# Loops written out as straight code, and all tile owners in registers, in a routed mixture-of-experts kernel

## The chip, the cores and the metric

The kernel runs on one core of a Trainium2 chip. The metric is the device time of one execution in microseconds (us); less is better. The engines are named as the profile names them: PE is TensorE's matmul array and PEld its weight load, DVE is VectorE, ACT is ScalarE, POOL is GpSimd, SP is SyncE. A "q" behind a name (PEldq, SPq) is that engine's instruction queue: register, branch, semaphore and DMA-issuing work, which the profile doesn't count as busy time.

## What is computed

The input `x` is 2 x 1024 rows of 256 numbers. A small decoder makes a 256 x 256 weight and a bias for each of the two batches from a conditioning vector; the rows go through this layer and then through a mixture of 8 experts, of which each row takes two, and a shared expert. The result is added to `x`.

```python
# condition layer
U = (mu @ W_dec + b_dec).reshape(B, IN_DIM + 1, K)
param = jnp.einsum('bik,kj->bij', U, V)
out = jnp.einsum('bsd,bde->bse', x, param[:, :-1, :]) + param[:, -1, :][:, None, :]
# experts, on x = out
logits = jnp.einsum('btd,ed->bte', x, gate_w)
_, idx = jax.lax.top_k(logits + lb_bias, 2)
w = jax.nn.sigmoid(jnp.take_along_axis(logits, idx, axis=-1))
w = w / (jnp.sum(w, axis=-1, keepdims=True) + 1e-06)
hidden = jnp.square(jax.nn.relu(jnp.einsum('nd,ehd->neh', xf, w1)))
expert_out = jnp.einsum('neh,edh->ned', hidden, w2)
moe_out = jnp.einsum('ned,ne->nd', expert_out, we)       # we: w at the chosen experts
sh = jnp.square(jax.nn.relu(jnp.einsum('btd,hd->bth', x, cfc)))
shared = jnp.einsum('bth,dh->btd', sh, cproj)
return x_in + moe_out + shared
```

## The kernel before

The 2048 rows are handled in two halves (g = 0 and 1) of 1024. Routing on DVE and PE sorts the rows of a half by expert into 23 tiles of 128 rows (GT = 23), so there are 46 tiles (NT = 46), of which each belongs to one expert, its **owner**. DVE writes the 23 owners of a half as integers into the row `owner` (`owners(g)`, line 973) and raises `owners_ready`. The owners of both halves are on hand early: those of the second are written during pair 3.

The tiles are worked off in 23 **pairs** of two (NQ = 23). For a pair q the engines do this:

- POOL fetches the rows of both tiles with two gathers (line 407) into a ring of three buffers (RING = 3); the gather for pair q waits until the transposes of pair q - 3 are done. From pair 16 on it also issues one gather of finished expert rows for each pair (`gather_y`, line 389), the first of which waits for the write of pair 11's result.
- PE, in `tile_pair` (line 660): first layer of pair q (24 weight loads and matmuls through line 432 to 434), four transposes of the rows of pair q + 1 (line 607), second layer of pair q - 1, four transposes of the hidden values of pair q (line 639). Where the weights of an expert lie in SBUF depends on the owner, so each of these matmuls has an address that PE's queue works out from a register.
- ACT and DVE between them: relu and square (lines 752, 1002), splitting of values in two halves for the matmuls (lines 804, 1099; 810, 1105), the copy of the result (line 816). SP writes the result to DRAM (line 339).

PE's queue is in order. In pair 0 `counts(1)` and in pair 7 `tokens(1)` (line 536), the routing of the second half, follow the pair. After pair 22 come the remaining chunks of the shared expert, POOL's last 16 gathers, the weighted sums and the writes of the result.

**Loops.** On PE, ACT and DVE the first 8 pairs (HEAD = 8) are straight code, the next 12 are a loop of 2 turns with 6 pairs each (TURN = 6, LOOPS = 2), the last 3 (TAIL) straight code again. On SP the writes run in loops of three (`write_all`, line 342), with the last two outside. In a loop the numbers that semaphores are waited for are worked out in registers.

**Owners in registers.** PE has 16 registers for owners (line 650). `load_experts` (line 654) fills them from the row `owner` with one instruction: 16 owners from word 0 before pair 0, and 14 from word 14 in pair 7, 14 from word 26 in pair 13 and 14 from word 38 in pair 19. The three later loads stand in `tile_pair` between the second layer of pair q - 1 and the transposes of line 639. `owner` is 12 words longer than the owners need, since the last load reads over their end; a memset (line 1024) clears that part at the beginning.

Of the kernel before, what the change touches and what calls it, by code (L numbers as in the profile page):

```python
# [24 lines left out]
I32 = mybir.dt.int32  # L25
# [7 lines left out]
E, H = 8, 256  # L33
MU, RANK = 128, 30
KD = D // P
CH = 512
NC = N // CH
CT = CH // P
G = 2
GN = N // G  # L40
GJ = GN // P
GC = NC // G

GT = (2 * GN + E * (P - 1)) // P
NT = G * GT
NQ = NT // 2
RING = 3
# [3 lines left out]
MUZ = 2 * LANE - 1  # L51
ORING = 4
GAP = 1
TURN = 2 * RING
EW = KD * H + KD * D
BIG = 3.0e38

# [12 lines left out]
def build_moe(nc, mu, small, small16, wdec, xT, xrows, experts, out):  # L70
# [7 lines left out]
    with ExitStack() as ctx:  # L78
        def sb(name, shape, dt=F32):
            return ctx.enter_context(nc.sbuf_tensor(name, shape, dt))  # L80
# [55 lines left out]
        oh_lane = sb("oh_lane", [P, 2 * GJ, P], F16)  # L136
        owner_cmp = sb("owner_cmp", [1, GT, E])
        owner_f = sb("owner_f", [1, GT])
        owner = sb("owner", [1, NT + 2 * TURN], I32)
        token_of = sb("token_of", [P, NT], I32)  # L140
        slot_i = sb("slot_i", [P, G, 2, GJ], I32)
        gate_s = sb("gate_s", [P, G, GJ * E])
# [129 lines left out]
        LAST = NQ - 1  # L272
        COUNTS_AT, TOKENS_AT = 0, 7
        HEAD = 2 + 2 * RING
        LOOPS = (NQ - HEAD - 1) // TURN
        TAIL = range(HEAD + TURN * LOOPS, NQ)
        BOUNDARY = (GT - 1) // 2
        assert GAP == 1

# [4 lines left out]
            if by_dve:  # L284
                engine.wait_ge(w_lo_dve, by_dve)

        assert GT % 2 == 1 and 0 < len(TAIL) <= TURN and 0 < LOOPS and NT % 2 == 0 and GJ * 2 * 256 == NC * KD * CH

        def for_pairs(engine, body):


            for q in range(HEAD):
                body(q, q % RING, q // RING)
            with engine.Fori(0, LOOPS) as i:
                for q0 in range(HEAD, HEAD + TURN):
                    body(TURN * i + q0, q0 % RING, TURN // RING * i + q0 // RING)
            for q in TAIL:
                body(q, q % RING, q // RING)

        def is_first(q):  # L300
# [2 lines left out]
        def is_last(q):  # L303
            return isinstance(q, int) and q == LAST
# [4 lines left out]
        @block.sync  # L309
        def _(sp):  # L310
            sp.dma_start(mu_sb[:, :], mu).then_inc(mu_loaded, 16)
            for n in range(WG):
                g = WG - 1 - n
                lo, hi = g * WK * (D + 1), min((g + 1) * WK, RANK) * (D + 1)
                sp.dma_start(wreg[:, lo:hi], wdec[:, lo:hi]).then_inc(wdec_loaded[n], 16)  # L315
                if n == 3:
                    sp.dma_start(pack[:, :], small).then_inc(small_loaded, 16)
                    sp.dma_start(pack16[:, :], small16).then_inc(small_loaded, 16)
            for c in range(NC):
                sp.dma_start(xo[:, c, :, :], xT[c]).then_inc(x_loaded[c], 16)  # L320
            for n in range(E + 1):
                if n < STAGE:

                    first = (N // P * D + (STAGE - 1 - n) * EW) // (WK * (D + 1))
                    sp.wait_ge(decoded, WG - first)
                else:
                    sp.wait_ge(w_hi, n - STAGE + 1)
                    wait_w_lo(sp, n - STAGE)
                e = (n + E) % (E + 1)
                sp.dma_start(stage[n % STAGE], experts[e]).then_inc(stage_loaded[n % STAGE], 16)  # L330
            sp.wait_ge(decoded, WG)
            sp.dma_start(acc[:, 0:CT * GAP, :], xrows_v[:, 0:CT * GAP, :]).then_inc(xrows_loaded[0], 16)
            sp.wait_ge(xt_done, RING)
            sp.dma_start(acc[:, CT * GAP:, :], xrows_v[:, CT * GAP:, :]).then_inc(xrows_loaded[1], 16)

            def write_y(g, q, r, n, written=None):

                sp.wait_ge(y_copied, n)
                sp.dma_start(y_v[g][bass.ds(q - g * BOUNDARY, 1)].rearrange("a p t d -> p (a t) d"),
                             y_sb[:, r, :, :]).then_inc(y_written[r] if written is None else written, 16)  # L340

            def write_all(g, first, end):
                loops = (end - first) // RING
                with sp.Fori(0, loops) as i:
                    for u in range(RING):
                        write_y(g, RING * i + (first + u), (first + u) % RING, RING * i + (first + u + 1))
                for q in range(first + RING * loops, end):
                    write_y(g, q, q % RING, q + 1)

            write_all(0, 0, BOUNDARY)  # L350
            write_y(1, BOUNDARY, BOUNDARY % RING, BOUNDARY + 1, edge_written)
            sp.wait_ge(edge_written, 16)
            write_y(0, BOUNDARY, BOUNDARY % RING, BOUNDARY + 1)
            write_all(1, BOUNDARY + 1, NQ)
            for g in range(G):
                for j in range(GJ):
                    sp.wait_ge(out_ready, g * GJ + j + 1)
                    t0 = (g * GJ + j) * P
                    sp.dma_start(out[t0:t0 + P, :], fin(g, j, 1)).then_inc(out_written, 16)
            sp.wait_ge(out_written, 16 * G * GJ)  # L360
# [64 lines left out]
        def _(pe):  # L425
# [221 lines left out]
            transpose_x(0, 1)  # L647
            shared_second(0, [0])

            owner_regs = [pe.alloc_register(f"owner{n}") for n in range(2 * HEAD)]  # L650

            def load_experts(first, pairs):

                pe.reg_load(owner_regs[0:2 * pairs], owner[0:1, bass.ds(2 * first, 2 * pairs)])

            def expert_values(n):

                return [pe.snap(r, min_val=0, max_val=E - 1) for r in owner_regs[2 * n:2 * n + 2]]

            def tile_pair(q, slot, turn, now, before, ahead=None, load=None):  # L660

                first_layer(now, q)
                if not is_last(q):
                    transpose_x((slot + 1) % RING, turn + (slot + 1) // RING + 1)
                if not is_first(q):
                    second_layer(before, q - 1)
                if is_first(q):
                    shared_second(0, [1])
                if load is not None:
                    load_experts(load, TURN + 1)  # L670
                coming = None if ahead is None else expert_values(ahead)
                transpose_h(q)
                return coming

            pe.wait_ge(owners_ready, 1)
            load_experts(0, HEAD)
            now, before = expert_values(0), None
            for q in range(HEAD):
                if q == HEAD - 1:
                    pe.wait_ge(owners_ready, G)  # L680
                coming = tile_pair(q, q % RING, q // RING, now, before,
                                   ahead=None if q == HEAD - 1 else q + 1,
                                   load=HEAD - 1 if q == HEAD - 1 else None)
                now, before = coming, now
                if q == COUNTS_AT:
                    counts(1)
                if q == TOKENS_AT:
                    tokens(1)
            with pe.Fori(0, LOOPS) as i:
                before, now = expert_values(0), expert_values(1)  # L690
                for u in range(TURN):
                    q0 = HEAD + u
                    coming = tile_pair(TURN * i + q0, q0 % RING, TURN // RING * i + q0 // RING, now, before,
                                       ahead=None if u == TURN - 1 else u + 2,
                                       load=TURN * i + q0 if u == TURN - 1 else None)
                    now, before = coming, now
            before, now = expert_values(0), expert_values(1)
            for u, q in enumerate(TAIL):
                coming = tile_pair(q, q % RING, q // RING, now, before, ahead=None if is_last(q) else u + 2)
                now, before = coming, now  # L700
            shared_first(GAP, [0])
            second_layer(before, LAST)
            shared_first(GAP, [1])
# [162 lines left out]
        def _(dve):  # L866
# [4 lines left out]
            def step(ins):  # L871

                ins.then_inc(route_step, 1)
                steps[0] += 1
                dve.wait_ge(route_step, steps[0])
# [145 lines left out]

            dve.wait_ge(small_loaded, 32)
            step(nc.vector.memset(scan[:, :, :], 0.0))
            step(nc.vector.memset(owner[:, NT:], 0))
            dve.wait_ge(gate_hi, 1)
            tt(gate_hl[:, :, :, 1], col("gate").rearrange("p (k e) -> p k e", e=E),
               gate_hl[:, :, :, 0].bitcast(F32), ALU.subtract).then_inc(gate_lo, 1)
# [81 lines left out]
            def tile_pair(q, slot, turn):  # L1109
                if is_first(q):  # L1110
                    square(z_ps, UNITS, UNITS, sh_lo)
                else:
                    square(z_ps, q + UNITS, q, htr_done)
                if not is_last(q):
                    split_xs(q + 2)
                if isinstance(q, int) and q < HEAD:
                    route_beside(q, 0)
                split_ht(q + 1)
                if isinstance(q, int) and q < HEAD:
                    route_beside(q, 1)  # L1120
# [105 lines left out]
```

## Time and profile before

| | us |
|---|---|
| median of 3 runs | 208.54 |
| lowest and highest run | 207.72 and 208.62 |
| span of the profiled execution, first to last instruction | 203.6 |
| median less span | 4.9 |

The profile is one execution; its own time isn't given apart from its span.

| engine | busy us | share of the span |
|---|---|---|
| PE | 158.8 | 78% |
| PEld | 143.1 | 70% |
| DVE | 125.0 | 61% |
| ACT | 100.0 | 49% |
| POOL | 95.9 | 47% |

The profile has several views. The page gives busy times and the chain of work that ended last: from the last instruction back to what released it, step by step. The same chain can be read in order of time. "Issue" in it is time in which the engine waited for nothing that the profile shows. The view by source line gives the instructions of a line, those of the queues too, with their durations. The view by stretches gives busy times, granted clock of PE (1.00 is 2.4 GHz, 0.50 is 1.2 GHz) and DMA traffic between two points in time.

### The profile page before, as it was taken

How to read it: one execution, taken by the hardware profiler on the slowest of the kernel's cores; microseconds unless marked ns; L12 is line 12 of the kernel's file. 1: busy time of each engine (PE TensorE's matmuls, PEld its weight loads, DVE VectorE, ACT ScalarE, POOL GpSimd, SP SyncE). 2: the span in 40 equal slices, each digit the busy share in tenths (PEclk: the TensorE clock that was granted, in tenths of full speed). 3: DMA queues.
4: the chain of work that ended last, by engine and by line, in shares of the span. 5: the costliest groups of instructions: out<-in, count | busy, mean ns of one | idle time of the engine just before them, and what ended most of it. 6: DMA issues, size and time to landing. Idle time of an engine off the chain costs nothing.

```text
span 203.6 us, 3851 instructions
## 1 busy us (share of the span) xinstructions
PE 158.8 (78%) x1210; PEld 143.1 (70%) x1211; DVE 125.0 (61%) x261; ACT 100.0 (49%) x173; POOL 95.9 (47%) x90
## 2 busy tenths in 40 slices
PE   1888999607895999999499993999975999997000
PEld 0326888606584999999399993999975997896000
DVE  0005799998985788977265652255641445899641
ACT  2005987522425545565256553365551649949330
POOL 0000582980437654553154540777777600378750
PEclk9999999555978799999999999699996999999855
DMA  5999533785107639644515444256665422354852
GB/s 167 413 412 407 230 101 110 237 245 183 55 4 243 170 97 356 220 126 115 148 50 158 136 147 161 75 159 183 172 155 170 151 76 81 103 155 115 247 144 89
DMA packets 20303, 34.44 MB, mean 169 GB/s; under 512 B 2560, under 2 KB 14976, under 8 KB 20288
## 3 DMA queue, kind: packets, MB, share of 16 engines
q1 hardware_dynamic: 14368, 21.91, 31.0%
q0 software_dynamic: 3744, 10.23, 19.5%
q10 hardware_dynamic: 2176, 2.10, 3.0%
q8 instruction: 9, 0.15, 0.3%
q14 instruction: 6, 0.05, 0.1%
HBM read 23.74 MB, written 10.49 MB: 168 GB/s over the span
## 4 chain that ended last, share of the span: by engine, by line
PE 47%; DVE 15%; DMA 12%; issue 11%; POOL 8%; SPq 3%; ACT 2%; POOLq 1%; ACTq 0%; DVEq 0%
PE bank L432 12%; PE bank L433 11%; PE bank L434 11%; DMA x_then_o<-xT_dram 7%; POOL wdec_region L389 7%; PE bank L639 5%; PE bank L607 5%; DVE xo_lo L890 3%; DMA wdec_region<-cond_rows,token_of 2%; SPq L315 2%; DMA scratch<-expert_rows,slot_i 2%; DMA expert_rows<-wdec_region 2%; PE bank L536 1%; DVE score L897 1%; DVE oh_lane L964 1%
## 5 line engine op out<-in xcount | busy, mean ns | idle before, releaser
L407 POOL DMA_INDIRECT wdec_region<-cond_rows,token_of x46 | 43.7, 949 | 38.4 <-PE bank L607 18.2
L432 PE MATMUL bank<-w_hl,pair_hl 128*128 (+1 forms) x192 | 59.0, 307 | 0.6 <-DVE wdec_region L1019 0.3
L433 PE MATMUL bank<-w_hl,pair_hl 128*128 (+1 forms) x192 | 55.0, 286 | 0.0
L434 PE MATMUL bank<-w_hl,pair_hl 128*128 (+1 forms) x192 | 54.7, 285 | 0.0
L432 PEld LDWEIGHTS bank<-w_hl,pair_hl 128*128 128x128 f32 x192 | 37.5, 195 | 1.7 <-issue 1.4
L433 PEld LDWEIGHTS bank<-w_hl,pair_hl 128*128 128x128 f32 x192 | 37.5, 195 | 0.0
L434 PEld LDWEIGHTS bank<-w_hl,pair_hl 128*128 128x128 f32 x192 | 37.3, 194 | 0.0
L1105 DVE TENSOR_TENSOR pair_hl<-bank,pair_hl 128x512 fp32r<-128x512 f32 x23 | 15.9, 692 | 29.8 <-ACT pair_hl L810 29.8
L1002 DVE SCALAR_TENSOR_TENSOR scratch<-bank,scratch 128x512 f32<-128x512 f32 x29 | 20.0, 691 | 16.7 <-ACT scratch L752 16.4
L752 ACT ACTIVATE scratch<-bank 128x512 f32<-128x512 f32 x29 | 17.3, 598 | 22.3 <-PE bank L434 22.2
L374 POOL TENSOR_TENSOR w_hl<-wdec_region,w_hl 128x1024 fp32r<-128x1024 f32 x7 | 17.6, 2528 | 11.5 <-ACT w_hl L721 11.5
L389 POOL DMA_INDIRECT wdec_region<-expert_rows,slot_i x14 | 14.6, 1043 | 17.7 <-DMA expert_rows<-wdec_region 13.7
L639 PE MATMUL bank<-pack,scratch 128*128 128x128 f32 x92 | 14.9, 287 | 9.9 <-issue 9.9
L816 ACT ACTIVATE wdec_region<-bank 128x512 f32<-128x512 f32 x23 | 13.8, 598 | 17.4 <-PE bank L434 17.4
L389 POOL DMA_INDIRECT x_then_o<-expert_rows,slot_i x16 | 15.1, 946 | 10.4 <-DMA expert_rows<-wdec_region 5.9
L810 ACT ACTIVATE pair_hl<-bank 128x512 fp32r<-128x512 f32 x23 | 13.7, 594 | 11.9 <-PE bank L639 11.9
L639 PEld LDWEIGHTS bank<-pack,scratch 128*128 128x128 f32 x92 | 11.0, 146 | 10.5 <-issue 10.5
L1099 DVE TENSOR_TENSOR pair_hl<-bank,pair_hl 128x256 fp32r<-128x256 f32 x46 | 17.2, 415 | 1.2 <-ACT pair_hl L804 1.2
L607 PE MATMUL bank<-pack,wdec_region 128*128 128x128 f32 x92 | 13.8, 273 | 1.7 <-DMA wdec_region<-cond_rows,token_of 1.7
L448 PE MATMUL bank<-wdec_region,mu_sb 128*32 128x257 f32 x120 | 10.6, 496 | 5.7 <-DMA wdec_region<-wdec_dram 5.7
L804 ACT ACTIVATE pair_hl<-bank 128x512 fp32r<-128x512 f32 x23 | 13.6, 593 | 1.6 <-PE bank L607 1.6
L367 POOL TENSOR_TENSOR xo_lo<-x_then_o,xo_hi 128x1024 fp32r<-128x1024 f32 x1 | 2.6, 2552 | 22.2 <-ACT xo_hi L716 22.2
(115 smaller groups left out, 294.1 us busy)
## 6 DMA issues: line engine op xcount, KB each, us to landing
expert_rows<-wdec_region SPq DMA_DIRECT2D x24, 256.0 KB, 2.9
wdec_region<-experts_dram SPq DMA_DIRECT2D x9, 512.0 KB, 4.7
wdec_region<-wdec_dram SPq DMA_DIRECT2D x7, 514.0 KB, 7.0
x_then_o<-xT_dram SPq DMA_DIRECT2D x4, 512.0 KB, 12.5
cond_rows<-scratch ACTq DMA_DIRECT2D x8, 256.0 KB, 3.1
wdec_region<-xrows_dram SPq DMA_DIRECT2D x1, 1536.0 KB, 7.7
out_dram<-x_then_o SPq DMA_DIRECT2D x8, 128.0 KB, 2.8
out_dram<-wdec_region SPq DMA_DIRECT2D x7, 128.0 KB, 3.1
```

The costliest lines, as they stand in the source:

```text
L374: nc.gpsimd.tensor_tensor(w_hl[:, e, 1, :], stage[n % STAGE], w_hl[:, e, 0, :].bitcast(F32), ALU.subtract).then_inc(w_lo, 1)
L389: nc.gpsimd.indirect_dma_start(out=fin(g, j, c), out_offset=None, in_=y_dram[g], in_offset=bass.IndirectOffsetOnAxis(ap=slot_i[:, g, c, j: ...
L407: nc.gpsimd.indirect_dma_start(out=xs[:, q % RING, t, :], out_offset=None, in_=rows_dram[g], in_offset=bass.IndirectOffsetOnAxis(ap=token_ ...
L432: mm(dst, s_hi, m_hi, start=(n == 0), stop=False)
L433: mm(dst, s_hi, m_lo, start=False, stop=False)
L434: last = mm(dst, s_lo, m_hi, start=False, stop=(n == len(terms) - 1))
L607: last = nc.tensor.transpose(x_ps[:, (t * KD + k) * P:(t * KD + k + 1) * P], xs[:, r, t, k * P:(k + 1) * P], ident)
L639: last = nc.tensor.transpose(ht_ps[:, (t * KD + k) * P:(t * KD + k + 1) * P], hid[:, t * H + k * P:t * H + (k + 1) * P], ident)
L752: copy(relus[buf], ps[:, :], ACT.Relu).then_inc(relu_done, 1)
L1002: stt(hids[buf], ps[:, :], 0.0, relus[buf], ALU.max, ALU.mult).then_inc(squared, 1)
L1099: tt(xs_hl[:, 1, t, :, :].rearrange("p k n -> p (k n)"), x_ps[:, t * KD * P:(t + 1) * KD * P], xs_hl[:, 0, t, :, :].rearrange("p k n -> p ...
L1105: tt(ht_hl[:, 1, :, :, :].rearrange("p t k n -> p (t k n)"), ht_ps[:, :], ht_hl[:, 0, :, :, :].rearrange("p t k n -> p (t k n)").bitcast(F ...
```

## The change

All loops on PE, ACT, DVE and SP become straight code over the 23 pairs (on SP: over the writes). PE gets 46 registers for owners; 23 are loaded from word 0 before pair 0, and 23 from word 23 in pair 7, at the place where the load of that pair was. The two loads in the loop, the 12 spare words of `owner` and their memset go. Which owner a pair uses, the order of the matmuls and all waits between engines stay; numbers that were worked out in registers become constants.

```diff
-TURN = 2 * RING
...
-        owner = sb("owner", [1, NT + 2 * TURN], I32)
+        owner = sb("owner", [1, NT], I32)
...
+        LOAD_AT = HEAD - 1
...
         def for_pairs(engine, body):
-            for q in range(HEAD):
-                body(q, q % RING, q // RING)
-            with engine.Fori(0, LOOPS) as i:
-                for q0 in range(HEAD, HEAD + TURN):
-                    body(TURN * i + q0, q0 % RING, TURN // RING * i + q0 // RING)
-            for q in TAIL:
+            for q in range(NQ):
                 body(q, q % RING, q // RING)
...
             def write_all(g, first, end):
-                loops = (end - first) // RING
-                with sp.Fori(0, loops) as i:
-                    for u in range(RING):
-                        write_y(g, RING * i + (first + u), (first + u) % RING, RING * i + (first + u + 1))
-                for q in range(first + RING * loops, end):
+                for q in range(first, end):
                     write_y(g, q, q % RING, q + 1)
...
-            owner_regs = [pe.alloc_register(f"owner{n}") for n in range(2 * HEAD)]
-            def load_experts(first, pairs):
-                pe.reg_load(owner_regs[0:2 * pairs], owner[0:1, bass.ds(2 * first, 2 * pairs)])
+            owner_regs = [pe.alloc_register(f"owner{n}") for n in range(NT)]
+            def load_experts(g):
+                pe.wait_ge(owners_ready, g + 1)
+                pe.reg_load(owner_regs[g * GT:(g + 1) * GT], owner[0:1, g * GT:(g + 1) * GT])
...
-                if load is not None:
-                    load_experts(load, TURN + 1)
-                coming = None if ahead is None else expert_values(ahead)
+                if q == LOAD_AT:
+                    load_experts(1)
+                coming = None if is_last(q) else expert_values(q + 1)
                 transpose_h(q)
                 return coming
-            pe.wait_ge(owners_ready, 1)
-            load_experts(0, HEAD)
+            load_experts(0)
             now, before = expert_values(0), None
-            for q in range(HEAD):
-                if q == HEAD - 1:
-                    pe.wait_ge(owners_ready, G)
...
+            for q in range(NQ):
+                coming = tile_pair(q, q % RING, q // RING, now, before)
                 now, before = coming, now
...
-            with pe.Fori(0, LOOPS) as i:
-                before, now = expert_values(0), expert_values(1)
-                for u in range(TURN):
-                    q0 = HEAD + u
-                    coming = tile_pair(TURN * i + q0, q0 % RING, TURN // RING * i + q0 // RING, now, before,
-                                       ahead=None if u == TURN - 1 else u + 2,
-                                       load=TURN * i + q0 if u == TURN - 1 else None)
-                    now, before = coming, now
...
-            step(nc.vector.memset(owner[:, NT:], 0))
```

## Rows read from the trace of the kernel before

**Rows 1.** The page: share of the chain that ended last, by engine.

```profile
PE 47%; DVE 15%; DMA 12%; issue 11%; POOL 8%; SPq 3%; ACT 2%; POOLq 1%; ACTq 0%; DVEq 0%
```

**Rows 2.** Chain in order of time (start, us, what): transposes of two loop pairs.

```profile
130.90 0.44 PE bank L607 x4
...
134.61 0.44 PE bank L607 x4
```

**Rows 3.** The same chain around pairs 7, 13 and 19.

```profile
96.16 0.44 PE bank L607 x4
...
98.01 2.98 issue
...
101.62 0.39 PE bank L536 x16
...
103.53 0.44 PE bank L607 x4
...
122.14 0.44 PE bank L607 x4
...
123.98 3.48 issue
...
149.58 0.44 PE bank L607 x4
...
151.43 3.46 issue
...
158.24 0.44 PE bank L607 x4
```

**Rows 4.** Line 654, one load each: ns min/median/max, first and last start.

```profile
L654 PEldq TENSOR_LOAD <-owner x1: 1561/1561/1561, 64.9 to 64.9; - x1
...
L654 PEldq TENSOR_LOAD <-owner x1: 3726/3726/3726, 97.2 to 97.2; - x1
...
L654 PEldq TENSOR_LOAD <-owner x1: 4019/4019/4019, 123.3 to 123.3; - x1
...
L654 PEldq TENSOR_LOAD <-owner x1: 4022/4022/4022, 150.7 to 150.7; - x1
```

**Rows 5.** Stretches: us, busy of PE, PEld, DVE, ACT, POOL, clock, DMA share, GB/s.

```profile
64.90:66.50 1.60, 1.60 (x13) 1.60 (x11) 0.51 (x2) 1.09 (x2) 1.29 (x2) 0.70 0.81 260
...
97.20:100.90 3.70, 0.81 (x7) 0.61 (x6) 1.15 (x4) 0.68 (x2) 0.62 (x1) 1.00 0.57 176
101.60:103.40 1.80, 1.80 (x30) 1.80 (x27) 1.04 (x5) 0.60 (x1) 0.06 (x1) 1.00 0.00 0
...
127.50:130.30 2.80, 2.80 (x13) 2.68 (x14) 0.69 (x1) 0.60 (x1) 2.19 (x3) 0.50 0.24 64
```

**Rows 6.** Timeline of PE (start, us, line): last shared matmul, first of pair 0.

```profile
67.06 0.41 PE L434 MATMUL bank<-w_hl,sh_hl 128*128 128x256 f32 x1
67.28 0.41 PE L432 MATMUL bank<-w_hl,pair_hl 128*128 x1
```

**Rows 7.** Timeline of POOL: gathers of lines 407 and 389, idle time before each.

```profile
127.21 0.94 POOL L389 DMA_INDIRECT x_then_o<-expert_rows,slot_i  x1 [5.88 <-DMA expert_rows<-wdec_region]
...
129.70 0.94 POOL L407 DMA_INDIRECT wdec_region<-cond_rows,token_of  x1 [0.30 <-issue]
...
160.96 0.94 POOL L389 DMA_INDIRECT x_then_o<-expert_rows,slot_i  x1 [0.30 <-issue]
175.62 1.06 POOL L389 DMA_INDIRECT wdec_region<-expert_rows,slot_i  x1 [13.71 <-DMA expert_rows<-wdec_region]
```

**Rows 8.** DMA issues: gathers of line 407, count, median us to landing.

```profile
wdec_region<-cond_rows,token_of POOLq DMA_INDIRECT x46, 3.3
```

**Rows 9.** Chain in order of time: the write of pair 22.

```profile
171.76 3.11 DMA expert_rows<-wdec_region
```

**Rows 10.** PE's branch back after pair 13; code fetches, 80 to 100 us.

```profile
L689 PEldq COMPARE_BRANCH x1: 231/231/231, 127.6 to 127.6; - x1
...
q8 instruction: 2, 0.03, 0.8%
```

More of the change, by code:

```diff
@@ L274, in build_moe @@
         HEAD = 2 + 2 * RING
-        LOOPS = (NQ - HEAD - 1) // TURN
-        TAIL = range(HEAD + TURN * LOOPS, NQ)
+        LOAD_AT = HEAD - 1
         BOUNDARY = (GT - 1) // 2
@@ L285, in wait_w_lo @@
                 engine.wait_ge(w_lo_dve, by_dve)
-        assert GT % 2 == 1 and 0 < len(TAIL) <= TURN and 0 < LOOPS and NT % 2 == 0 and GJ * 2 * 256 == NC * KD * CH
+        assert GT % 2 == 1 and NT % 2 == 0 and GJ * 2 * 256 == NC * KD * CH
         def for_pairs(engine, body):
-            for q in range(HEAD):
-                body(q, q % RING, q // RING)
-            with engine.Fori(0, LOOPS) as i:
-                for q0 in range(HEAD, HEAD + TURN):
-                    body(TURN * i + q0, q0 % RING, TURN // RING * i + q0 // RING)
-            for q in TAIL:
+            for q in range(NQ):
                 body(q, q % RING, q // RING)
@@ L648, in _, with expert_values, tile_pair @@
             shared_second(0, [0])
-            owner_regs = [pe.alloc_register(f"owner{n}") for n in range(2 * HEAD)]
-            def load_experts(first, pairs):
-                pe.reg_load(owner_regs[0:2 * pairs], owner[0:1, bass.ds(2 * first, 2 * pairs)])
-            def expert_values(n):
-                return [pe.snap(r, min_val=0, max_val=E - 1) for r in owner_regs[2 * n:2 * n + 2]]
-            def tile_pair(q, slot, turn, now, before, ahead=None, load=None):
+            owner_regs = [pe.alloc_register(f"owner{n}") for n in range(NT)]
+            def load_experts(g):
+                pe.wait_ge(owners_ready, g + 1)
+                pe.reg_load(owner_regs[g * GT:(g + 1) * GT], owner[0:1, g * GT:(g + 1) * GT])
+            def expert_values(q):
+                return [pe.snap(r, min_val=0, max_val=E - 1) for r in owner_regs[2 * q:2 * q + 2]]
+            def tile_pair(q, slot, turn, now, before):
                 first_layer(now, q)
@@ L668, in tile_pair @@
                     shared_second(0, [1])
-                if load is not None:
-                    load_experts(load, TURN + 1)
-                coming = None if ahead is None else expert_values(ahead)
+                if q == LOAD_AT:
+                    load_experts(1)
+                coming = None if is_last(q) else expert_values(q + 1)
                 transpose_h(q)
                 return coming
-            pe.wait_ge(owners_ready, 1)
-            load_experts(0, HEAD)
+            load_experts(0)
             now, before = expert_values(0), None
-            for q in range(HEAD):
-                if q == HEAD - 1:
-                    pe.wait_ge(owners_ready, G)
-                coming = tile_pair(q, q % RING, q // RING, now, before,
-                                   ahead=None if q == HEAD - 1 else q + 1,
-                                   load=HEAD - 1 if q == HEAD - 1 else None)
+            for q in range(NQ):
+                coming = tile_pair(q, q % RING, q // RING, now, before)
                 now, before = coming, now
@@ L688, in _ @@
                     tokens(1)
-            with pe.Fori(0, LOOPS) as i:
-                before, now = expert_values(0), expert_values(1)
-                for u in range(TURN):
-                    q0 = HEAD + u
-                    coming = tile_pair(TURN * i + q0, q0 % RING, TURN // RING * i + q0 // RING, now, before,
-                                       ahead=None if u == TURN - 1 else u + 2,
-                                       load=TURN * i + q0 if u == TURN - 1 else None)
-                    now, before = coming, now
[L697 to L700, printed above, removed]
             shared_first(GAP, [0])
```

## The prediction

> **What bounds the kernel now.** I read the chain of work that ended last first, then the chain in order of time, then what TensorE's instruction queue did where the chain names no engine, and last the POOL queue, which would be late next.
>
> The chain by engine shows TensorE (PE) with the largest share and "issue", time in which no engine was waited for, with 11% [rows 1]. In order of time the stretch from about 65 to 164 us is a row of 23 tile pairs, one after another on PE. The four transposes of line 607 come once in each pair, so the distance between two of their rows is the length of a pair: 134.61 - 130.90 = 3.71 us [rows 2]; the pairs without anything special lie between 3.65 and 3.77 us. Pairs 1 to 6 are straight code, pairs 8 to 19 are loop code, and both have this length. So the loop as such costs PE nothing from pair to pair.
>
> Three pairs are longer [rows 2, 3]. Pair 7, from 96.16 to 103.53, takes 7.37 us. Pair 13 (the last of the loop's first turn), from 122.14 to 130.90, takes 8.76 us, and pair 19 (the last of its second turn), from 149.58 to 158.24, takes 8.66 us. In each the chain has a piece of "issue", of 2.98, 3.48 and 3.46 us, ahead of the transposes of line 639. What stands in the queue there is the load of 14 owners into registers: it starts at 97.2 and lasts 3.73 us, so it ends at 100.94, and the transposes start at 100.99. The two in the loop last 4.02 us [rows 4]. PE's queue is in order, so nothing behind the load reaches the array before it ends. The load starts while about 0.8 us of matmuls are still queued, which is why 3.73 us of load show as 2.98 us of stall.
>
> **The change, part by part.**
>
> *The two loads in the loop go.* Pair 13 loses 8.76 - 3.71 = 5.05 us, pair 19 loses 8.66 - 3.71 = 4.95 us. Of the 5.05 us, 3.48 are the stall; the other 1.57 us are the clock: after it the granted clock is 0.50 for 2.8 us (1.2 GHz instead of 2.4), while after the 2.98 us stall of pair 7 it stays at 1.00 [rows 5]. Sum: **-10.0 us**.
>
> *The first load grows from 16 registers to 23.* Now it starts at 64.9, takes 1.56 us and ends at 66.47, while PE is still on the shared expert's matmuls; the last of these starts at 67.06 and the first of the pair follows at 67.28 without a gap [rows 4, 6]. So it is hidden today, by about 0.8 us. The trace has no load of 23. From below: the price of the 16, no change, 0. From above: the dearest price per register, 4.02 / 14 = 0.287 us, 6.6 us in all, exposed up to some 5 us. The four rows have two prices: 1.56 / 16 = 0.098 us for a register when the load begins at word 0 of the tile, 0.266 to 0.287 us when it begins at words 14, 26 and 38. DMA traffic doesn't explain it: the cheap load ran beside the heavier traffic, 260 against 176 GB/s [rows 5]. What else differs is where the load begins and how many registers it takes (16 against 14). The new first load begins at word 0 too, so I take the near row: 23 x 0.098 = 2.24 us, end at 67.15, the address arithmetic behind it, and the pair starts some **0.3 us** late.
>
> *The second load, in pair 7, grows from 14 to 23,* and begins at word 23. From below 3.73 us, if a load has a fixed price: 0. I take the static row of the same place: 23 x 0.266 = 6.12 us (upper end 6.6 us). It ends at 97.2 + 6.12 = 103.33; the stall is 103.38 - 98.01 = 5.37 us instead of 2.98. A stall longer than the 3.46 us ones should cost the clock as they did, 1.57 us. Pair 7 then takes 3.71 + 5.37 + 1.57 and the 0.39 us of tokens(1) (line 536), 11.04 us instead of 7.37 [rows 3]: **+3.7 us**. Nothing hides it: transpose_h(7) is queued behind it, ACT's split_ht and DVE behind that, and all later pairs.
>
> The Trainium skill ("Runtime: NRT & Kernel Launch", Instruction fetch mechanics) speaks against this part: a register load costs about 200 ns for each register, "even for bulk". By it 23 registers take 4.6 us at either place (an estimate), the first load is exposed by 2.4 us, the second adds 2.1 us, and the time would be about 203.3 us. The rows have half of that figure at the first load and a third more at the others, and I go by the rows.
>
> *What is late next: POOL.* Without the stall of pair 13, PE wants the rows of pair 17 at 133.27 on the old time (122.14 + 3 x 3.71). POOL is held until 127.21 by the first gather of expert rows, which waits for pair 11's write, and issues the second gather of pair 17 at 129.70 [rows 7]; a gather lands 3.3 us after issue in the middle [rows 8], at 133.0, and a slower one a little after PE wants it: 0 to 0.3 us. From there POOL does three gathers for a pair, 1.25 us from start to start in the 26 of them from 129.70 to 160.96, so 3.75 against 3.71 us: 5 x 0.04 = 0.2 us more. I take **+0.3 us**, with 0 and 0.6 as ends. At the end POOL is free at 161.9 us and waits till 175.62 for pair 22's write; that wait is 13.7 us and shrinks by the gain that comes after pair 7, which is 10 us at most. So POOL doesn't become the bound, and the last 32 us of the kernel move forward whole: the write of 171.76, the 16 gathers, the last sums [rows 7, 9].
>
> *Edits with one answer.* The branch back on PE takes 0.23 us while transposes are queued ahead of it: 0 [rows 10]. PE's straight code needs about two more fetches of code; two of them fell between 80 and 100 us [rows 10], in pairs of 3.70 to 3.77 us: 0, and if that cover were gone, 0.8% of 16 engines x 20 us / 2 = 1.3 us each. The loops of ACT, DVE and SP, their register arithmetic and branches lie beside PE's pairs, and SP's last writes (pairs 21, 22) are outside its loop already: 0. The memset that goes stood ahead of a wait for loads at 10 us: 0.
>
> **Sum.** -10.0 + 0.3 + 3.7 + 0.3 = -5.7 us. The profiled span is 203.6 us, so 197.9 us. The median of the runs is 208.54 us, 4.9 us above the span; I carry these 4.9 us over: **202.8 us**.
>
> **The rivals.**
>
> *B, the count decides, not where the load begins:* only the load of 16 was cheap, and 23 at word 0 cost 0.266 us each as well. The first load then ends at 71.03; the pair starts 4.0 us late, and the clock's drop lasts longer, about 0.5 us. -10.0 + 4.5 + 3.7 + 0.3 = -1.5 us: 207.0 us. For it: 14 and 23 are both no multiple of four or eight, 16 is. Against it: three of the four rows differ in the start as well, so the rows can't tell. With the upper prices it ends at 208.5, no change.
>
> *C, a load has a price for itself, not for a register:* 3.73 us stays, the first stays hidden. -10.0 + 0.3 = -9.7 us: 198.8 us. For it: the loads of 14 and 16 don't rise with the count. Against it: then the first should not be 2.4 times cheaper.
>
> *D, slower:* word 23 is less even than 14, 26 and 38, and every register of the second load needs two reads: 23 x 0.532 = 12.2 us, 6.1 us more than I took. With the first load as in B: -10.0 + 4.5 + 9.8 + 0.3 = +4.6 us: 213.1 us. Place: pair 7, which grows by the load's time less 2.4 us. With the first load as in B it decides from a second load of 7.6 us (0.33 us for a register), with the first load as forecast from 11.8 us (0.51 us). For it: the price did rise once with the start. Against it: the dynamic starts at 26 and 38 rise only from 0.266 to 0.287.
>
> *E, the 23 don't go in one instruction* and are split in 16 and 7: the first load is 1.56 + 7 x 0.266 = 3.4 us, exposed by 1.4 us: 203.9 us. It falls into the forecast's surroundings.
>
> **How the numbers follow.** Forecast with E 0.60, B 0.22, C 0.09, D 0.09. This kernel's measurement can tell about 0.5% from no change, 1.04 us: faster means below 207.5 us. Forecast, E and C are faster; B lies at that bound with 207.0 to 208.5, of which I give 0.09 to faster and 0.13 to same; D is slower. Faster 0.78, same 0.13, slower 0.09. The range reaches from C's side, 199.2, leaving out most of C, to 207.8 in the middle of B, leaving out D and B's upper end.
>
> **What would show it.** Right: two register loads instead of four, the first ending near 67.2 and the second lasting about 6 us; no "issue" piece and no clock of 0.50 in pairs 8 to 22; all of these at 3.7 us; pair 7 at about 11 us. Wrong: a gap ahead of the first pair's first matmul (B); pair 7 unchanged at 7.4 us (C) or over 16 us (D); pairs 17 to 22 above 3.8 us with PE waiting for gathers (POOL mis-sized); an "issue" piece at a place without a load (code fetch).

## The result, and the profile of the changed kernel

| | before | after |
|---|---|---|
| median of 4 runs, us | 208.18 | 201.45 |
| lowest and highest run, us | 207.72 and 208.62 | 200.54 and 203.66 |
| ratio after to before, 95% interval | | 0.9646 (0.9602 to 0.9690) |
| span of the profiled execution, us | 203.6 | 198.7 |

The changed kernel is faster by 3.5%. (The ratio goes by undisturbed runs alone, so it isn't the quotient of the medians.) The forecast was 202.8 us, with a range of 199.2 to 207.8.

On the page the chain that ended last has less PE than before and twice the POOL [rows 1]:

```profile
PE 36%; POOL 16%; DVE 15%; DMA 13%; issue 13%; SPq 2%; ACT 2%; POOLq 1%; ACTq 0%; DVEq 0%
```

PE's queue has two register loads instead of four. Line 644 is the load, 654 before; the columns are those of [rows 4]:

```profile
L644 PEldq TENSOR_LOAD <-owner x1: 2480/2480/2480, 65.4 to 65.4; - x1
...
L644 PEldq TENSOR_LOAD <-owner x1: 5901/5901/5901, 97.5 to 97.5; - x1
```

The chain in order of time (start, us, what) shows what the second load does. Line 596 is the transposes of the next pair's rows, 607 before, so the distance of two of its rows is again the length of a pair; line 628 is the transposes of the hidden values:

```profile
96.49 0.44 PE bank L596 x4
98.34 5.25 issue
103.59 1.11 PE bank L628 x4
...
107.88 0.85 PE bank L596 x4
...
112.23 0.44 PE bank L596 x4
...
127.06 0.44 PE bank L596 x4
...
129.58 2.00 DMA expert_rows<-wdec_region
131.58 0.93 POOL x_then_o L378
...
152.84 4.72 DMA wdec_region<-cond_rows,token_of
157.61 0.66 PE bank L596 x4
```

Pair 7 takes 107.88 - 96.49 = 11.39 us, of which 5.25 us are the stall behind the load, and pair 8 takes 4.35 us. From pair 9 on there is no "issue" piece at a load any more: pairs 9 to 12 take 3.71 us each in the chain, and so does pair 13 (8.76 us before [rows 3]), whose start and end stand in the timeline of PE (it puts both 0.16 us earlier than the chain):

```profile
126.90 0.60 PE L596 MATMUL bank<-pack,wdec_region 128*128 128x128 f32 x4
...
130.61 0.60 PE L596 MATMUL bank<-pack,wdec_region 128*128 128x128 f32 x4
```

From 131.58 to 152.84 the chain runs through POOL, gather after gather, and ends in a gather that takes 4.72 us to land. PE itself waits for a gather only there, for the rows of pair 22; the pairs ahead of that keep 3.70 to 3.77 us.

Stretches (columns as in [rows 5]): the first load, the second, and the time after the second:

```profile
65.40:67.90 2.50, 2.50 (x13) 2.50 (x12) 0.95 (x4) 1.25 (x3) 1.89 (x2) 0.50 0.80 236
...
97.50:103.40 5.90, 0.84 (x8) 0.64 (x6) 1.18 (x4) 0.71 (x2) 0.65 (x1) 0.91 0.37 84
103.60:106.60 3.00, 3.00 (x27) 2.94 (x28) 1.16 (x5) 0.60 (x1) 0.18 (x1) 0.50 0.00 0
106.60:109.00 2.40, 2.40 (x13) 2.40 (x13) 0.78 (x3) 0.83 (x2) 0.77 (x1) 0.50 0.24 61
109.00:110.00 1.00, 1.00 (x10) 1.00 (x10) 0.84 (x3) 0.36 (x1) 0.94 (x1) 0.93 0.04 8
```

PE works for 0.84 of the 5.9 us of the second load. After it the granted clock is 0.50 (1.2 GHz) until about 109.1, well into pair 8: PE works at that level for 5.5 us, against 2.9 us after the load of pair 13 in the kernel before (127.46 to about 130.4 [rows 5]). During the first load PE is busy all the time.

### The profile page after: what moved, and what is told of

Same layout as the page of the kernel before. It is cut to its first block, busy times and chain, and to the rows that moved or that the text cites. A ratio compares the mean times of both kernels' runs of the same rounds, so it can differ in the third digit from the quotient of the medians.

```text
span 198.7 us, 3722 instructions
## 1 busy us (share of the span) xinstructions
PE 159.2 (80%) x1210; PEld 143.7 (72%) x1210; DVE 125.4 (63%) x260; ACT 100.1 (50%) x173; POOL 96.1 (48%) x90
## 4 chain that ended last, share of the span: by engine, by line
PE 36%; POOL 16%; DVE 15%; DMA 13%; issue 13%; SPq 2%; ACT 2%; POOLq 1%; ACTq 0%; DVEq 0%
PE bank L421 9%; PE bank L423 8%; PE bank L422 8%; POOL wdec_region L378 7%; POOL wdec_region L396 6%; DMA wdec_region<-cond_rows,token_of 5%; DMA wdec_region<-wdec_dram 5%; PE bank L596 4%; PE bank L628 3%; DVE xo_lo L863 3%; POOL x_then_o L378 3%; DMA expert_rows<-wdec_region 2%; DMA scratch<-expert_rows,slot_i 2%; SPq L308 2%; PE bank L525 2%
## 5 line engine op out<-in xcount | busy, mean ns | idle before, releaser
L421 PEld LDWEIGHTS bank<-w_hl,pair_hl 128*128 128x128 f32 x192 | 36.9, 192 | 1.4 <-issue 1.3
L422 PEld LDWEIGHTS bank<-w_hl,pair_hl 128*128 128x128 f32 x192 | 37.0, 193 | 0.0
L423 PEld LDWEIGHTS bank<-w_hl,pair_hl 128*128 128x128 f32 x192 | 36.8, 192 | 0.0
L628 PE MATMUL bank<-pack,scratch 128*128 128x128 f32 x92 | 14.4, 280 | 5.3 <-issue 5.3
L596 PE MATMUL bank<-pack,wdec_region 128*128 128x128 f32 x92 | 14.9, 287 | 2.2 <-DMA wdec_region<-cond_rows,token_of 2.2
L596 PEld LDWEIGHTS bank<-pack,wdec_region 128*128 128x128 f32 x92 | 11.1, 147 | 3.0 <-issue 2.0
```

Of the source, the lines that this page charges most:

```text
L421: mm(dst, s_hi, m_hi, start=(n == 0), stop=False)
L422: mm(dst, s_hi, m_lo, start=False, stop=False)
L423: last = mm(dst, s_lo, m_hi, start=False, stop=(n == len(terms) - 1))
L596: last = nc.tensor.transpose(x_ps[:, (t * KD + k) * P:(t * KD + k + 1) * P], xs[:, r, t, k * P:(k + 1) * P], ident)
L628: last = nc.tensor.transpose(ht_ps[:, (t * KD + k) * P:(t * KD + k + 1) * P], hid[:, t * H + k * P:t * H + (k + 1) * P], ident)
```

## The experiments

All times are set against runs of the kernel before on the same chip. The line of the transposes of the next rows is 596 to 598 in the kernels made from the changed one, and 607 in those made from the one before; that of the load is 644 to 646, or 654.

**Straight code with the four loads of before.** If the loops cost something, this shows it: 16 registers from word 0, and in pairs 7, 13 and 19 14 registers from words 14, 26 and 38.

```diff
-            owner_regs = [pe.alloc_register(f"owner{n}") for n in range(NT)]
+            owner_regs = [pe.alloc_register(f"owner{n}") for n in range(2 * HEAD)]
...
-                if q == LOAD_AT:
-                    load_experts(1)
+                if q in (7, 13, 19):
+                    load_experts(q, 7)
...
```

> The changed kernel's straight code on all engines, but with the kernel before's 16 owner registers and its four loads (16 from word 0, then 14 from words 14, 26 and 38 in pairs 7, 13 and 19). Theory 'the loads are all of it': pairs 13 and 19 are long again (8.3 to 8.8 us, an issue piece of about 3.2 us, clock at 0.50 after it), the static loads last about 3.7 us instead of 4.0, and the time is that of the kernel before less at most 0.8 us: 207.4 to 208.5 us. Rival 'the loops cost something by themselves' (branch back, code that has to be fetched again, numbers worked out in registers): pairs 13 and 19 stay long but the time falls by more than 1.5 us, below 206.7 us.

Measured: 209.1 us against 208.17, ratio 1.0033 (0.9984 to 1.0083). The load in pair 13 and its stall are back in code without a loop:

```profile
L645 PEldq TENSOR_LOAD <-owner x1: 4051/4051/4051, 126.5 to 126.5; - x1
```

```profile
125.41 0.44 PE bank L596 x4
127.26 3.40 issue
...
133.52 0.85 PE bank L596 x4
```

The load takes 4.05 us (4.02 in the loop [rows 4]). The pair takes 8.11 us and pair 14 behind it, into which the half clock reaches here, 4.48 us; together they are about as long as in the kernel before (12.59 and 12.47 us). The time lies above the 207.4 to 208.5 us that were expected, but not clear of the kernel before. Writing the loops out gains nothing that these runs show; the gain of the change comes from the loads.

**The second load at word 24.** One word of `owner` is left free, so that the second half begins at word 24 instead of 23; number and place of the loads stay.

```diff
-        owner = sb("owner", [1, NT], I32)
+        owner = sb("owner", [1, 48], I32)
+        OWN = (0, 24)
...
-                pe.reg_load(owner_regs[g * GT:(g + 1) * GT], owner[0:1, g * GT:(g + 1) * GT])
+                pe.reg_load(owner_regs[g * GT:(g + 1) * GT], owner[0:1, OWN[g]:OWN[g] + GT])
...
```

> The changed kernel with one word left free between the two halves of the owner row, so that the second load of 23 begins at word 24 instead of 23. Theory 'the start sets the price': the second load takes about 2.5 us like the first (2.48 us in the changed kernel), pair 7 falls from 11.4 to about 6.1 us (3.71 + 1.73 stall + 0.4 tokens + 0.3), the clock stays at 1.00 after it, and the time is some 5.5 us less, about 196 us. Rival 'the place sets the price' (what else runs in pair 7 makes each register dearer there): 5.9 us as now, 201.5 us.

Measured: 195.86 us, ratio 0.9389 (0.9280 to 0.9499). The load falls from 5.90 to 2.10 us, the stall from 5.25 to 1.45 us, and pair 7 to 102.45 - 96.59 = 5.86 us:

```profile
L645 PEldq TENSOR_LOAD <-owner x1: 2102/2102/2102, 97.6 to 97.6; - x1
```

```profile
96.59 0.44 PE bank L597 x4
98.44 1.45 issue
...
102.45 0.44 PE bank L597 x4
```

After this shorter stall the clock doesn't fall (stretch behind it, granted clock 1.00):

```profile
100.00:103.00 3.00, 3.00 (x39) 2.99 (x40) 1.49 (x6) 1.11 (x3) 0.74 (x1) 1.00 0.28 92
```

One word of space gives 5.6 us more on the medians, almost as much again as the whole change (6.7 us).

**Starts exchanged.** The same with `OWN = (1, 24)`: the early load gets the odd start, the late one the even one.

> The changed kernel with the owner row shifted by one word: the first load of 23 begins at word 1, the second at word 24. The count and the places stay, cheap and dear starts are exchanged. 'The start sets the price': the first load takes about 5.9 us and PE waits some 3.9 us ahead of pair 0's first matmul, the second takes 2.5 us; about 200 us. 'The place sets the price': 2.5 and 5.9 us as in the changed kernel, 201.5 us.

Measured: 200.73 us (one run). The prices change places with the starts:

```profile
L645 PEldq TENSOR_LOAD <-owner x1: 6682/6682/6682, 66.2 to 66.2; - x1
...
L645 PEldq TENSOR_LOAD <-owner x1: 2107/2107/2107, 103.9 to 103.9; - x1
```

The stall now stands ahead of pair 0:

```profile
68.30 4.93 issue
```

Neither the count (23 in both) nor the place decides, but the word at which a load begins.

**A scan.** Behind PE's last work, 16 loads in a row with other starts and counts, each followed by a small matmul that uses its last register; the row has 48 words, cleared at the beginning.

```diff
+            for at_, n_ in ((0, 1), (0, 4), (0, 8), (0, 16), (0, 14), (0, 23), (2, 14), (14, 14), (1, 16), (2, 16),
+                            (4, 16), (8, 16), (1, 23), (24, 23), (0, 23), (14, 14)):
+                pe.reg_load(owner_regs[0:n_], owner[0:1, at_:at_ + n_])
...
```

> As the kernel with starts at words 0 and 24, with 16 more owner loads at the end of PE's work, each followed by one small matmul that uses the last register (its result goes nowhere): counts 1, 4, 8, 16, 14, 23 from word 0; 14 from words 2 and 14; 16 from words 1, 2, 4 and 8; 23 from words 1, 24 and 0; 14 from word 14 again. The time means nothing, only the durations are read. 'A load reads four words at a time where its start is a multiple of four words, and single words elsewhere', with 0.70 us for the instruction and 0.217 us for a read (from 1.56 us = 4 reads and 3.73 us = 14 reads): 0.9, 0.9, 1.1, 1.6 us for 1, 4, 8, 16 from word 0; 14 from word 0 about 1.8 (3 reads of four and 2 of one); 23 from word 0 about 2.4; 14 from words 2 and 14 3.7; 16 from words 1 and 2 4.2, from words 4 and 8 1.6; 23 from word 1 5.7, from word 24 2.4. Rival 'a price for each register, higher off the beginning of the row': 16 from words 4 and 8 and 23 from word 24 as dear as from word 1 (4.2 and 5.7).

Measured (one run), in the order of the list: 4, 8, 16 and 14 registers from word 0, 14 from word 14, 16 from words 1, 2, 4 and 8, 23 from words 1 and 24, and 14 from word 14 again:

```profile
L685 PEldq TENSOR_LOAD <-owner x1: 343/343/343, 177.9 to 177.9; - x1
L685 PEldq TENSOR_LOAD <-owner x1: 597/597/597, 178.4 to 178.4; - x1
L685 PEldq TENSOR_LOAD <-owner x1: 1572/1572/1572, 179.2 to 179.2; - x1
L685 PEldq TENSOR_LOAD <-owner x1: 2697/2697/2697, 182.7 to 182.7; - x1
...
L685 PEldq TENSOR_LOAD <-owner x1: 4065/4065/4065, 189.1 to 189.1; - x1
L685 PEldq TENSOR_LOAD <-owner x1: 3796/3796/3796, 193.4 to 193.4; - x1
L685 PEldq TENSOR_LOAD <-owner x1: 3797/3797/3797, 197.4 to 197.4; - x1
L685 PEldq TENSOR_LOAD <-owner x1: 1110/1110/1110, 201.4 to 201.4; - x1
L685 PEldq TENSOR_LOAD <-owner x1: 1113/1113/1113, 202.7 to 202.7; - x1
L685 PEldq TENSOR_LOAD <-owner x1: 5442/5442/5442, 204.0 to 204.0; - x1
L685 PEldq TENSOR_LOAD <-owner x1: 2088/2088/2088, 209.6 to 209.6; - x1
...
L685 PEldq TENSOR_LOAD <-owner x1: 3342/3342/3342, 214.2 to 214.2; - x1
```

All of these but one fit one reading. From a start at a multiple of four words a load takes four registers with one read, and what is left over singly; from any other start it reads each register by itself. The first read costs 0.31 to 0.34 us, each further one about 0.25 us: (1.110 - 0.343) / 3 = 0.256 for 16 registers in four reads, (2.088 - 0.343) / 7 = 0.249 for 23 in five fours and three singles; 5.442 / 23 = 0.237 us for each of 23 single ones. A longer way into the row costs nothing: words 4, 8 and 24 are as cheap as word 0. The reads of four are a model that fits the durations; no view shows a single read. The row that doesn't fit is 14 from word 0: five reads by the model, 1.3 us, but it took 2.70 us, longer than 16 and 23 from the same word. It ran beside DMA traffic of 244 GB/s; but the 16 ahead of it, beside 246 GB/s, cost 0.39 us a read, and it would take 0.54 us a read here. No run repeats it without traffic, so what a count of 14 costs from such a start stays open. The terms that I had expected, 0.70 us fixed and 0.217 us for a read, were wrong: hardly anything is fixed.

Beside DMA traffic a load is mostly dearer. The same 14 from word 14 took 4.07 us beside 163 GB/s and 3.34 us beside none, both at a clock of 0.50. The 16 from word 0 took 1.57 us beside 246 GB/s (the stretch below, traffic in the last column), the 16 from word 4 1.11 us beside none. It isn't in step with the traffic: 14 from word 2 took 3.35 us beside 123 GB/s.

```profile
179.20:180.80 1.60, 0.73 (x7) 0.58 (x6) 1.38 (x2) 1.60 (x5) 1.30 (x2) 1.00 0.88 246
```

**The loops stay, the loads begin at multiples of four.** The kernel before, with loads of 16 registers from words 12, 24 and 36 instead of 14 from 14, 26 and 38; the registers of a pair are then two further on.

```diff
...
-                    load_experts(load, TURN + 1)
+                    load_experts(load - 1, TURN + 2)
...
```

> The kernel before with all its loops, its 16 registers and its four loads, but each load takes 16 owners and begins two words earlier, at words 12, 24 and 36, multiples of four. Theory 'the gain comes from the price of the loads, and the loops are innocent': each load takes 1.1 to 1.6 us instead of 3.7 to 4.0, shows as 0.4 to 0.9 us of stall, the clock stays at 1.00 behind it, pairs 7, 13 and 19 take 4.3 to 4.9 us, and the time falls by 11 to 14 us against the kernel before, to 194.5 to 197.5 us, below that of the changed kernel. Rival 'loads with an address from a register, or the branch behind them, are dear by themselves': the two loads in the loop stay at 3 us or more, the time stays above 200 us.

Measured: 195.58 us against 208.01, ratio 0.9389 (0.9321 to 0.9457); its four runs (195.20 to 196.82) all lie below all seven of the kernel before (207.35 to 210.65). All three loads in the pairs are at the quiet price, and the stall of pair 13 is 0.58 us instead of 3.48 [rows 3]:

```profile
L654 PEldq TENSOR_LOAD <-owner x3: 1118/1122/1123, 98.7 to 145.9; - x3
```

```profile
121.09 0.44 PE bank L607 x4
122.94 0.58 issue
...
126.09 0.44 PE bank L607 x4
```

Pair 13 takes 5.00 us, a little more than the 4.3 to 4.9 expected. With its loops this kernel is some 6 us below the changed one (201.45) and level with the version at word 24. It was not the number of loads that was dear, but where they begin. (The edit also takes 16 registers instead of 14; that 16 from words 1 and 2 took 3.80 us in the scan shows that the count alone doesn't make a load cheap.)

**Six loads of 8, and later gathers.** Two steps that follow. The first loads 8 registers at a time, from words 0, 8, 16, 24, 32 and 40, before pair 0 and in pairs 1, 5, 7, 10 and 14.

```diff
+            LOADS = {1: 8, 5: 16, 7: 24, 10: 32, 14: 40}
...
-                if q == LOAD_AT:
-                    load_experts(1)
+                if q in LOADS:
+                    load_experts(LOADS[q])
...
```

> As the kernel with starts at words 0 and 24, but the 46 owners come in six loads of 8, each beginning at a multiple of 8 words: before pair 0 and in pairs 1, 5, 7, 10 and 14, all at the place of the old load. Theory 'a load costs PE only what lasts longer than the matmuls already queued': 8 owners are two reads, 0.6 to 0.9 us with traffic, the queue covers about 0.75 us, so pair 7 falls from 5.86 to about 4.1 us (3.71 and 0.39 of tokens) and pairs 1, 5, 10 and 14 stay within 0.2 us of what they were; 1.7 us less than with two loads, about 194.2 us. Rival 'each load breaks the run of matmuls, however short': 0.5 us or more in each of the five pairs, no gain, 196 us.

Measured: 194.83 us, ratio 0.9342 (0.9278 to 0.9406); against the version with two loads (0.9389, 0.9280 to 0.9499) the time shows no more than a tendency. Pair 7 takes 4.35 us instead of 5.86. The loads of 0.6 us are nearly covered by the matmuls queued ahead of them: those in pairs 10 and 14 make their pairs longer by 0.15 us each, those in pairs 1 and 5 by nothing.

The second leaves the two loads at words 0 and 24 and lets POOL begin with its gathers of finished expert rows at pair 19 instead of 16:

```diff
-                if q >= BOUNDARY + 5:
+                if q >= BOUNDARY + 8:
```

> As the kernel with starts at words 0 and 24, but POOL begins with its gathers of finished expert rows at pair 19 instead of 16. Theory 'POOL is what is late next': pairs 17 to 22, which took 3.98, 3.76, 3.76, 3.71, 3.70 and 4.88 us, go back to 3.71 us, 1.5 us less, about 194.4 us. Rival 'the gain is given back at the end': three more gathers (3.75 us) stand after the loop, POOL is free later than the last write lands, and the time stays at 195.9 us.

Measured: 195.09 us, ratio 0.9380 (0.9294 to 0.9465), so on the time no more than a tendency (195.86 without). The six lengths that the expectation names are those from the transposes of one pair's rows to those of the next, up to the rows of pairs 17 to 22; as pairs are counted here they are pairs 15 to 20. In the chain the detour through POOL is gone; these pairs all take 3.70 or 3.71 us, the last of them, pair 20, among them:

```profile
148.68 0.44 PE bank L597 x4
...
152.38 0.44 PE bank L597 x4
```

> The six loads of 8 and the later gathers together. If the two gains are independent: 195.9 - 1.7 - 1.5 = 192.7 us. If the loads in pairs 10 and 14 or POOL's end take one of them back: 194 us or more.

Both together: **193.55 us** against 208.48, ratio 0.9277 (0.9213 to 0.9341), the lowest median of all versions, though not the 192.7 us of two independent gains. Its pairs from 15 to 20 take 3.70 to 3.72 us, and pair 7 takes 101.86 - 97.51 = 4.35 us:

```profile
97.51 0.44 PE bank L597 x4
...
101.86 0.44 PE bank L597 x4
```

**Both kernels once more, unchanged.** The profiled executions had shown the kernel before with a clock that stayed up behind pair 7's stall and the changed one with a clock that fell; these two runs were to show whether that belongs to the kernels.

> The kernel before, unchanged, for a second profile of it. The first one had a span of 203.6 us, while its timed runs have spans around 206.5 us. 'The clock after pair 7 makes the difference': in a usual execution the clock falls to 0.50 after the 3 us stall of pair 7 too, pairs 7 and 8 together take 12.5 to 12.9 us instead of 11.1, and the span is 205 to 207. 'It is elsewhere': pairs 7 and 8 take 11.1 us again.

> The changed kernel, unchanged, for a second profile of it. If the clock falls already during the routing, as in the second profile of the kernel before, the owners are written near 66.5 us instead of 64.7, the first load of 23 isn't hidden whole any more (pair 0 is 0.5 to 1.2 us longer than the 5.59 us of the kernel before in that case), and pairs 7 and 8 take 15.5 to 16 us again, 2 us more than in the second profile of the kernel before, not the 4.7 us more that the two first profiles show.

Measured, one run each: 210.34 us (span 208.5) and 203.91 us (span 202.1). Kernel before, chain of pairs 7 and 8, and the stretch behind the stall:

```profile
97.26 0.44 PE bank L607 x4
99.11 2.98 issue
...
106.35 0.85 PE bank L607 x4
...
111.03 0.44 PE bank L607 x4
```

```profile
102.10:105.10 3.00, 3.00 (x28) 2.94 (x29) 1.18 (x5) 0.60 (x1) 0.20 (x1) 0.50 0.02 7
```

This time a stall of the same 2.98 us as in [rows 3] is followed by a clock of 0.50, and pairs 7 and 8 take 111.03 - 97.26 = 13.77 us instead of 11.10, more than the 12.5 to 12.9 expected: the clock stays at 0.50 until about 108.4. Changed kernel, first load and its stall:

```profile
L644 PEldq TENSOR_LOAD <-owner x1: 3227/3227/3227, 66.4 to 66.4; - x1
```

```profile
67.48 2.56 issue
```

This time the first load is not hidden: PE does nothing from 67.48 to 70.04, and pair 0 takes 8.03 us instead of 5.60 in the second profile of the kernel before, 2.4 us more where 0.5 to 1.2 were expected. In that second profile the load of 16 isn't hidden whole either: it leaves 0.94 us of "issue". In the first profile of the changed kernel PE's shared work ran at half clock until behind the load's end (65.4 to 67.9, above) and covered it. So both the clock behind pair 7 of the kernel before and the cover of the first load differ from one execution to the next. Why the clock falls in one and not in the other stays open.

## Why the prediction was right, and where it was not

The span from first profile to first profile, by stretches, between the starts of the next rows' transposes in pairs 7, 9 and 21 and the start of POOL's last 16 gathers (175.62 before [rows 7], 170.58 after):

| stretch | before, starts | after, starts | forecast | measured |
|---|---|---|---|---|
| up to pair 7 | 96.16 | 96.49 | +0.3 | +0.33 |
| pairs 7 and 8 | to 107.26 | to 112.23 | +3.7 | +4.64 |
| pairs 9 to 20 | to 161.89 | to 157.61 | -9.7 | -9.25 |
| pair 21 to the last gathers | to 175.62 | to 170.58 | 0 | -0.76 |
| rest | to 203.6 | to 198.7 | 0 | +0.14 |
| sum | | | -5.7 | -4.9 |

**The loads in the loop: right.** Pairs 13 and 19 lost both stall and clock, from 8.76 and 8.66 to 3.71 and 3.76 us, 9.95 us against 10.0 foreseen. That their cost was stall plus clock, and not the loop, is shown twice: with straight code and the old loads it comes back, with loops and other starts it goes. One reading ahead of this is off: pair 4 takes 3.93 us, not 3.65 to 3.77, but it takes 3.90 us in the changed kernel too, so the sum doesn't feel it.

**The first load: duration near, cover wrong in general.** 2.48 us against 2.24. The trace of one execution showed 0.8 us of cover; the cover isn't the same in each execution. In the first profile nothing was exposed (the +0.33 lie ahead of pair 0: it takes 4.70 against 4.82 us); in the second 2.56 us were. The step that failed is "0.3 us", taken from a single execution without asking whether the work that hides the load runs at the same clock in the next.

**The second load: right in kind and in its own size, its clock too small.** 5.90 us against 6.12, stall 5.25 against 5.37, pair 7 11.39 against 11.04. The term that was mis-sized is the clock, taken over from pair 13 as 1.57 us. Pairs 7 and 8 grew by 4.64 us, of which the longer stall makes 5.25 - 2.98 = 2.27; the other 2.37 us are the clock, which stays at 0.50 for 5.5 us of PE's work instead of 2.9. 0.62 us of it fall into pair 8 (4.35 us against 3.73), where the prediction wanted to see no clock of 0.50. And the net price was too high for an execution in which the kernel before pays the clock behind pair 7 as well, as in the second of its two profiles: from second profile to second profile pairs 7 and 8 grow by 15.24 - 13.77 = 1.5 us, and what comes before them by 99.95 - 97.26 = 2.7 us. Together 4.2 us, against 4.0 forecast for the two loads: the sum held by luck, while its terms did not.

**POOL: named rightly, too small.** 0.3 us with 0.6 as the upper end was forecast. In the chain above the eight pairs from 127.06 to 157.61 take 30.55 us, 0.87 us more than 8 x 3.71. Nearly all of it is the last of them, 4.54 us, which waits for a gather that landed after 4.72 us instead of the 3.3 us in the middle [rows 8]; the rows of pair 17, for which the forecast had expected it, cost PE no wait. The step that failed is taking the median of the landings for each: PE waits for the slow ones. With the gathers of expert rows put off the wait is gone.

**The end: nearly whole.** The last part moved forward with the pairs, and 0.76 us more: the write of pair 22 starts at 167.7, 2.9 us ahead of the gathers, against 3.9 us before (171.76 [rows 9] to 175.62). Why it lands sooner stays open.

**The carry-over: wrong.** I added 4.9 us, the median less the span of the one profiled execution. In each run of which both numbers stand the time is 1.8 us above the span (200.54 and 198.7, 201.34 and 199.5, 203.66 and 201.8, and the two second profiles). So the profiled execution of the kernel before had taken about 205.4 us and was 2.8 us faster than the median, not a usual one; the clock that stayed up behind pair 7 makes about as much, 2.7 of the 4.9 us between the two spans of this kernel. That it is the reason in the timed runs is not shown, as they have no profile. The forecast of 202.8 against 201.45 measured is made up of this: +0.8 us that the sum missed, -3.1 us for 1.8 instead of 4.9, and +0.9 us by which the changed kernel's profiled execution was faster than its median, -1.4 us in all. That it came so near is in part luck: 3.1 us too much stood for what that one execution had not paid.

**The rivals.** B (the count decides, 207.0 us) falls: 23 registers from word 0 were cheap. C (a price for each load, 198.8 us) falls: from 14 to 23 registers the second load grew from 3.73 to 5.90 us. D (two reads for a register at word 23, 213.1 us) falls: 5.90 / 23 = 0.257 us, the price of the others. E (the load split in two) falls: one instruction each. That the place of the start was the likelier cause than the count could be read from [rows 4]; that it is the start modulo four words could not, since the rows held no start like 12 or 24.

The Trainium skill ("Runtime: NRT & Kernel Launch", Instruction fetch mechanics) gives about 200 ns for a register even in bulk, for the register loads from HBM that it speaks of; the row `owner` lies in SBUF. The runs agree with that for a single read (0.24 us), but not for a load that begins at a multiple of four words: 2.09 / 23 = 0.091 us for a register. The same section says that a taken branch to code outside the pages on hand breaks the sequential fetch, and names this as a reason why kernels prefer straight code; here the straight code of the first experiment was not faster than the loops (1.0033), so no run shows such a cost.

## What to carry to other kernels

An instruction in an in-order queue costs what is not covered by the work already queued ahead of it: here 0.8 us of matmuls nearly hide a load of 0.6 us, and not one of 6 us, and a long stall costs the clock on top. So before a rare and dear instruction is made rarer, ask why it is dear: one free word, or a load two registers longer, was worth 6 to 12 us, and all loops written out nothing. And a time is forecast from the span of several executions or with the run's own overhead; one profile can be a lucky one.

## What was not expected of the hardware

- A load of registers that begins at a multiple of four words is cheap, as if four came with one read: 16 from word 4 take 1.11 us, 16 from word 2 3.80 us. (14 from word 0 took 2.70 us beside 244 GB/s, and that isn't explained.) One that begins elsewhere doesn't get back into step: 14 from word 14 take 3.34 us, 0.239 us each, though word 16 lies in them.
- The same load is dearer beside DMA traffic, if not in step with it: 14 from word 14 took 3.34 us beside none and 4.07 us beside 163 GB/s; 23 from word 0 took 2.48 us in one execution and 3.23 us in another.
- After the stalls of some 3.5 us in the first profile of the kernel before PE worked at a granted clock of 0.50 for about 3 us, after the stall of 5.25 us for 5.5 us; after the one of 1.45 us the clock stayed at 1.00. After 2.98 us it stayed at 1.00 in one execution, and in another PE worked at 0.50 for 6.3 us.
